# Attention half of a one-layer tower: PSUM banks by stage, new orders for every engine, expert choice in three batches, a new opening

### What is the reference?

```python
emb = word_e + seg_e + posi_e + modal_e + delay_e + age_e + npi_e   # delay_e, age_e: sin(tau * w + b)
h = layer_norm(emb, ln_gamma, ln_beta, 1e-12)
# attention on _layernorm(h)
qkv = x @ qkv_w.T + qkv_b
q = rms_norm(q, q_norm_w)
k = rms_norm(k, k_norm_w)
w = softmax(einsum('bhnd,bhmd->bhnm', q, k) * scale)
h = h + (einsum('bhnm,bhmd->bhnd', w, v) as rows) @ proj_w.T + proj_b
# experts on _layernorm(h)
normed = rms(x) * ln_w
probs = softmax(normed @ w_router)
expert_idx = argmax(probs)
priority = cumsum(onehot(expert_idx), axis=1)
keep = onehot * (priority <= 64)
out_e = relu(normed @ wi[e]) @ wo[e]      # for the kept tokens of each expert
h = h + x + max(probs) * where(routed, out_e, normed)
```

### Which lines change?

All eight banks are one tensor now. Three banks hold the scores, of one sequence at a time; one (`psum_t`) takes the transposed input, v and one transposed operand, two (`psum_q`) q and k of each sequence, two (`psum_m`) the rest. The engines' orders are written by turns in which three pairs are in work at once (`t - 1`, `t - 2`, `t - 3`); the loops are written out. The guard scores and the scores contract over 32 rows where they contracted over 16 (the added rows are zeros). The choice of the expert keeps in each pair only the maximum and its mask; the index, the one-hot, the counts and the slots are made in three batches of 8, 6 and 2 sequences. The 16 list writes of POOL follow each batch. In the opening the sine embeddings go by pairs over three groups of banks and four buffers, the tables of the first four sequences are gathered into buffers of their own without adding, and added by DVE; the ids are prepared in fewer instructions; TensorE has ten bfloat16 matmuls ahead of its first work; ScalarE loads the sine table before its first work. SyncE stores a row before its output and loads expert 13 earlier. The expert half is as before.

```diff
--- before.py
+++ after.py
...
-WAVE = 4
+BATCHES = ((0, 8), (8, 6), (14, 2))
...
-        psum = [ctx.enter_context(nc.psum_tensor(f"psum{u}", [P, 4, 512], F32)) for u in range(2)]
-        psum_s = [psum[u][:, 0:3, :] for u in range(2)]
-        psum_m = [psum[u][:, 3, :] for u in range(2)]
+        banks = ctx.enter_context(nc.psum_tensor("psum", [P, 8, 512], F32))
+        psum = [banks[:, 4 * u:4 * u + 4, :] for u in range(2)]
+        psum_s = banks[:, 0:3, :]
+        psum_t = banks[:, 3, :]
+        psum_q = [banks[:, 4 + u, :] for u in range(2)]
+        psum_m = [banks[:, 6 + u, :] for u in range(2)]
...
+            def gather_plain(i):
+
+                for k in range(4):
+                    if k == 3 and i == 0:
...
-                            out=h_all[:, n * D:(n + 1) * D], out_offset=None, in_=tables[k],
+                            out=terms[i][:, k, u, :], out_offset=None, in_=tables[k],
                             in_offset=bass.IndirectOffsetOnAxis(ap=ids[:, n, k:k + 1], axis=0),
-                            compute_op=ALU.add,
-                        ).then_inc(sem(f"gathered{n}"), 16)
+                        ).then_inc(gathered(n), 16)
+
+            def gather(i, k):
+
+                for u, n in seqs(i):
+                    if k == 0:
+                        pool.wait_ge(sem("timed"), i + 1)
+                    else:
+                        pool.wait_ge(gathered(n), landed(n) + 16 * k)
+                    G.indirect_dma_start(
+                        out=h_all[:, n * D:(n + 1) * D], out_offset=None, in_=tables[k],
+                        in_offset=bass.IndirectOffsetOnAxis(ap=ids[:, n, k:k + 1], axis=0),
+                        compute_op=ALU.add,
+                    ).then_inc(gathered(n), 16)
 
...
+            def pool_turn(t):
+                if live(t - 3):
+                    p3(t - 3)
+                if 2 <= t and live(t):
+                    p1(t)
+                if t in (2, 4):
+                    gather(t + 2, 0)
+                    gather(t + 3, 0)
+                if t in (3, 5):
+                    gather(t + 1, 2)
+                    gather(t + 2, 2)
+                if 2 <= t and live(t):
+                    p2(t)
+                if t in (2, 4):
+                    gather(t + 2, 1)
+                    gather(t + 3, 1)
+                if t in (3, 5):
+                    gather(t + 1, 3)
+                    gather(t + 2, 3)
+                if t == 8:
+                    enlist(0)
+                if t == 10:
+                    enlist(1)
 
             pool.wait_ge(sem("g"), 3)
...
+            gather_plain(0)
+            gather_plain(1)
+            p1(0)
+            p2(0)
+            gather(2, 0)
+            gather(3, 0)
+            p1(1)
+            p2(1)
+            for k in range(1, 4):
+                gather(2, k)
+                gather(3, k)
+            turns(pool_turn)
+            enlist(2)
...
+            def plain_rows(i):
+
+                x = terms[i]
...
+                for k in (0, 2):
+                    V.tensor_tensor(x[:, k, :, :], x[:, k, :, :], x[:, k + 1, :, :], ALU.add).then_inc(sem("plain"), 1)
+                h = h_all[:, 2 * i * D:2 * (i + 1) * D].rearrange("p (u d) -> p u d", u=2)
+                dve.wait_ge(sem("timed"), i + 1)
+                for k in range(2):
+                    dve.wait_ge(sem("plain"), 4 * i + k + 1)
+                    dve.wait_ge(sem("plain"), 4 * i + 2 + k)
+                    V.tensor_tensor(h, h, x[:, 2 * k, :, :], ALU.add).then_inc(sem("plain"), 1)
...
+            def cm(i):
 
...
+                    V.tensor_scalar(eq[:, n, :], psum_m[u][:, LG:LG + NE], cols(small[u], TOP, 1), None, ALU.is_equal).then_inc(sem("eq"), 1)
...
+            def first_of(b):
+
+                first, count = BATCHES[b]
+                key, best = rank_a[:, 0:count, :], rank_max[:, 0:count]
+                dve.wait_ge(sem("eq"), first + count)
+                freed(dve, sem("p_place"), b)
+                rank_step(V.tensor_tensor(key, eq[:, first:first + count, :], rev_iota[:, :].unsqueeze(1).broadcast_to([P, count, NE]), ALU.mult))
+                rank_step(V.tensor_reduce(best, key, AX, ALU.max))
+                V.tensor_tensor(chosen[:, 0:count, :], key, best.unsqueeze(2).broadcast_to([P, count, NE]), ALU.is_equal).then_inc(sem("chosen"), 1)
...
+            def place(b):
+
+                first, count = BATCHES[b]
+                a, c, best, at, split, col = rank_a[:, 0:count, :], rank_b[:, 0:count, :], rank_max[:, 0:count], rank_at[:, 0:count], rank_split[:, 0:count], rank_col[:, 0:count]
+                prio, tot = (psum_m[1][:, k * P:k * P + count * NE].rearrange("p (n e) -> p n e", e=NE) for k in range(2))
+                dve.wait_ge(sem("p_place"), b + 1)
+                dve.wait_ge(sem("chosen"), b + 1)
+                rank_step(V.tensor_scalar(a, prio, float(CAP), BIG, ALU.is_gt, ALU.mult))
+                for k in range(count):
+                    n = first + k
+                    dve.wait_ge(sem("bases"), n + 1)
+                    to = bases[:, n + 1, :] if n + 1 < NSEQ else total[:, :]
+                    V.scalar_tensor_tensor(to, tot[:, k, :], float(CAP), bases[:, n, :], ALU.min, ALU.add).then_inc(sem("bases"), 1)
+                rank_step(V.tensor_tensor(a, a, prio, ALU.add))
...
+                rank_step(V.tensor_tensor(a, a, bases[:, first:first + count, :], ALU.add))
+                rank_step(V.tensor_tensor(a, a, chosen[:, 0:count, :], ALU.mult))
+                rank_step(V.tensor_reduce(at, a, AX, ALU.add))
...
+                V.tensor_scalar(slots[:, first:first + count], at, float(SPLIT * NE - NLISTS), None, ALU.add).then_inc(sem("slots"), 1)
...
+            def dve_turn(t):
+                if live(t - 1) and t > 1:
+                    ed(t - 1)
+                if live(t - 3):
+                    od(t - 3, 1)
+                if live(t - 1) and t > 1:
+                    st2(t - 1)
+                if live(t - 2):
+                    gd(t - 2, 0)
+                if live(t - 1) and t > 1:
+                    sh2(t - 1)
+                if live(t - 3):
+                    rs(t - 3, 0)
+                    rs(t - 3, 1)
+                    st3(t - 3)
+                    nm3(t - 3)
+                    v3(t - 3)
+                if live(t) and t > 1:
+                    es(t)
+                if live(t - 3):
+                    sc3(t - 3)
+                if live(t - 2):
+                    gd(t - 2, 1)
+                if live(t - 3):
+                    cm(t - 3)
+                    if t - 3 in (3, 6, 7):
+                        first_of(batch_of(2 * (t - 3)))
+                if live(t - 1):
+                    sqr(t - 1, 0)
+                if live(t - 3):
+                    cc(t - 3)
+                    un(t - 3)
+                if live(t - 1):
+                    sqr(t - 1, 1)
+                    hn(t - 1)
+                if t - 3 in (3, 6, 7):
+                    place(batch_of(2 * (t - 3)))
+                if live(t - 1):
+                    mu(t - 1, 0)
+                if live(t - 2):
+                    od(t - 2, 0)
+                if live(t - 1):
+                    mu(t - 1, 1)
+                if t == 1:
+                    es(1)
+
...
+            def gs(i, u):
+
+                pe.wait_ge(sem(f"kT{u}"), i + 1)
+                pe.wait_ge(sem(f"qT{u}"), i + 1)
+                if u == 0:
+                    freed(pe, sem("probs1"), i)
+                else:
+                    pe.wait_ge(sem("probs0"), i + 1)
                 for h in range(HEADS):
                     c, g = divmod(h, GROUPS)
-                    rows_ = slice(g * HPAD, g * HPAD + HD)
-                    last = T.matmul(psum_s[u][:, g, c * P:(c + 1) * P], qT[u][rows_, c * P:(c + 1) * P],
+                    rows_ = slice(g * HPAD, (g + 1) * HPAD)
+                    last = T.matmul(psum_s[:, g, c * P:(c + 1) * P], qT[u][rows_, c * P:(c + 1) * P],
                                     kT[u][rows_, c * P:(c + 1) * P], start=True, stop=True)
-                last.then_inc(sem("p_guard"), 1)
...
+                if u == 1:
+                    for b, (first, count) in enumerate(BATCHES):
+                        if first + count == 2 * i:
+                            place(b)
+                            pe.wait_ge(sem("bases"), first + count + 1)
+                            pe.wait_ge(sem("rank"), RANK_STEPS * b + 5)
...
-            def turn_pair(i):
-                if live(i):
-                    attend(i, 0)
-                    attend(i, 1)
-                    turn_pv(i, 0)
-                    turn_pv(i, 1)
-                if live(i + 1):
-                    turn_qk(i + 1, 0)
-                if live(i):
-                    turn_o(i, 0)
-                    turn_o(i, 1)
-                    project(i, 0)
-                    project(i, 1)
-                if live(i + 1):
-                    turn_qk(i + 1, 1)
```

(218 more changed lines are left out.)

757 lines of the change are left out of this document (354 added, 403 removed).

### What does the profiler show before the change?

How to read it: one execution, slowest core, us unless ns; L and a number is a source line. 1 busy time by engine, 2 the same in 40 slices (tenths; PEclk the granted TensorE clock), 3 DMA queues, 4 the chain that set the end, 5 groups by cost and what they waited for, 6 DMA issues and landing times.

```text
span 491.9 us, 8635 instructions
## 1 busy us (share of the span) xinstructions
PE 366.5 (74%) x3104; PEld 249.1 (51%) x3104; DVE 259.3 (53%) x905; ACT 164.5 (33%) x307; POOL 224.9 (46%) x190
## 2 busy tenths in 40 slices
PE   5740366969879698796987967510899999999991
PEld 2320245557566575665756656310365556556550
DVE  6334144084664847648465364476165655665630
ACT  0441123354253542535425344200233333333330
POOL 1178747627367273671011110213366666667520
PEclk9999996595785957759577595755799999999996
DMA  2033493303624435344040070797111112112200
GB/s 69 27 48 49 86 266 49 49 2 48 149 36 73 115 47 130 61 70 117 1 143 5 25 216 2 207 297 184 51 45 50 46 49 66 45 43 57 58 5 1
DMA packets 39482, 37.96 MB, mean 77 GB/s; under 512 B 6214, under 2 KB 37683, under 8 KB 39438
## 3 DMA queue, kind: packets, MB, share of 16 engines
q1 hardware_dynamic: 25680, 24.20, 17.6%
q0 software_dynamic: 13184, 12.63, 15.1%
q10 hardware_dynamic: 576, 0.59, 0.4%
HBM read 30.97 MB, written 7.21 MB: 78 GB/s over the span
## 4 chain that ended last, share of the span: by engine, by line
PE 56%; DVE 19%; DMA 9%; issue 6%; POOL 4%; ACT 3%; POOLq 0%; ACTq 0%
PE psum L1182 10%; PE psum L1161 7%; PE psum L984 7%; PE psum L985 6%; PE psum L1034 6%; PE psum L1138 4%; PE psum L1166 4%; DVE guard L730 3%; PE psum L1173 2%; PE psum L978 2%; DMA weights<-in_posi_table,ids 2%; POOL weights L344 2%; DMA weights<-in_word_table,ids 2%; DMA weights<-in_npi_table,ids 2%; POOL small L358 2%
## 5 line engine op out<-in xcount | busy, mean ns | idle before, releaser
L931 DVE COPY shared<-weights 128x1152 f32 x96 | 69.6, 767 | 19.7 <-issue 10.5
L415 POOL DMA_INDIRECT tower_out<-shared,oidx x24 | 36.6, 1527 | 43.4 <-DVE shared L945 43.1
L1182 PE MATMUL psum<-shared 128*64 128x192 f32 x576 | 52.1, 330 | 0.9 <-ACT shared L580 0.9
L984 PE MATMUL psum<-shared,weights 96*128 96x192 f32 (+1 forms) x96 | 48.4, 600 | 3.6 <-ACT weights L464 3.6
L1182 PEld LDWEIGHTS psum<-shared 128*64 128x64 f32 x576 | 39.2, 137 | 19.4 <-issue 13.8
L985 PE MATMUL psum<-shared,weights 97*128 97x192 f32 (+1 forms) x96 | 45.2, 566 | 0.0
L369 POOL DMA_INDIRECT expert_lists<-tok_col,slot_i x16 | 16.7, 1043 | 61.5 <-DVE slot_i L842 59.1
L353 POOL TENSOR_TENSOR small<-small,mhalf 128x2 f32<-128x2 f32 x16 | 16.9, 1059 | 49.0 <-DVE small L676 49.0
L1161 PE MATMUL psum<-shared 128*64 128x384 f32 x192 | 37.6, 514 | 2.2 <-ACT shared L572 2.1
L344 POOL DMA_INDIRECT weights<-in_word_table,ids x16 | 25.4, 1590 | 23.5 <-DVE weights L659 20.0
L945 DVE SCALAR_TENSOR_TENSOR shared<-psum,shared 128x192 f32<-128x192 f32 x24 | 10.0, 418 | 48.9 <-PE psum L1182 48.9
(11 more groups left out here) (169 smaller groups left out, 728.5 us busy)
## 6 DMA issues: line engine op xcount, KB each, us to landing
weights<-in_wo SPq DMA_DIRECT2D x16, 576.0 KB, 6.7
weights<-in_wi SPq DMA_DIRECT2D x32, 192.0 KB, 4.8
weights<-in_wi SPq DMA_DIRECT2D x32, 96.0 KB, 5.3
token_rows<-shared SPq DMA_DIRECT2D x14, 192.5 KB
tower_out<-shared SPq DMA_DIRECT2D x14, 96.0 KB
token_rows<-shared ACTq DMA_DIRECT2D x2, 192.5 KB, 8.0
blk_token<-expert_lists,blk_entry POOLq DMA_INDIRECT x24
shared<-token_rows,blk_token POOLq DMA_INDIRECT x24, 3.3
```

The source lines that it names most:

```text
L415: G.indirect_dma_start(out=out, out_offset=bass.IndirectOffsetOnAxis(ap=oidx[q % 2][:, :], axis=0), in_=res[q % 2], in_offset=None, bounds ...
L931: V.tensor_copy(w_now[q % 2][k][:, lo:hi], weights[:, bass.ds(at[k] + lo, hi - lo)]).then_inc(sem(("wi_now", "wo_now")[part]), 1)
L984: T.matmul(dst, xt[0:HALF, 0:P], w[0:HALF, 0, start:start + width], start=True, stop=False)
L1182: last = T.matmul(psum[q % 2][k * BT:(k + 1) * BT, 3, 0:D], hidT[:, c * P + k * BT:c * P + (k + 1) * BT], w_now[q % 2][k][:, WI_COLS + c * ...
```

### What were the times without the change?

| | |
|---|---|
| time, median of 3 runs | 494.11 us (489.0 to 494.72) |
| the profiled execution | 493.64 us, span 491.9 us |
| busy share of the span | PE 74%, DVE 53%, PEld 51%, POOL 46%, ACT 33% |
| mean granted clock of TensorE | 0.818 |

### What did the forecast say?

The prediction took TensorE to bound a pair, partly through its clock and waits for the guard and normalized q and k. It summed 494 - 45 - 20 + 8 - 5 = 432 us, said 430 us, range 405 to 462 us.

### Faster or slower?

The kernel now needs 10.2% less time.

The changed kernel takes 442.11 us (median of 10 runs, 439.99 to 445.34), against 493.78 us in the same series for the kernel before: ratio 0.898, 95% interval 0.894 to 0.901. The profiled execution has a span of 439.3 us and a mean granted clock of 0.757 (before: 0.818).

What follows compares the result with a forecast made beforehand.

Steps and rivals of the forecast that it cites:

- the opening: Start until TensorE turns the first normalized input at 56.62 us: plain gathers and sines by pairs save about 20 us.
- Seven periods of the pairs: Between guard scores of successive pairs: about 31 us each falls to 24.5 us, seven times 6.4 giving 45 us.
- the step from the first input to the first guard scores: The fill between the opening and the first guard scores, 18 us, shrinks by some 5 us.
- the hand-over to the experts: After the last logits at 320.6 us: hand-over and experts together, 171 us, hardly touched and left alone.
- the wait for the third pair: VectorE waits in the third turn for tables POOL gathers after the second pair's powers: perhaps 8 us given back.
- The first part: In each period of the pairs: without waits for the guard and normalized q and k, about 4.5 us less.
- The second part: In each period of the pairs: a denser TensorE keeps more clock, estimated at another 2 us less.
- The experts: End of the kernel, first expert block at 345.0 us: within the last part of 171 us, left alone.
- The serial loop: Chain input, q/k, norm, turn, guard serial per pair: at 34 us, periods give 21 us more, about 505 us; slower: 0.03.

### Why was the prediction right in direction and nearly in size, and which term was off?

**Outcome.** The forecast was 430 us in a range of 405 to 462 us; the kernel takes 442.1 us, down from 493.8 us. The main cause of the gain is idle time of TensorE that went, above all in the opening: the first normalized input reaches TensorE at 32.0 us where it came at 56.6 us, and that is 24.6 of the 52.6 us by which the profiled span fell. Seven periods of the pairs gave 17.4 us, the step from the first input to the first guard scores 4.0 us, the hand-over to the experts 5.8 us. TensorE's busy time over the span fell by only 6.7 us (366.5 to 359.8). That the forecast came within some 12 us is in part luck. The periods, with the wait for the third pair in them, gave 17.4 us where 37 were forecast; the opening, the step to the first guard scores and the last two stages gave 35.2 us where 25 were.

**The opening (forecast 20 us less, measured 24.6).** The forecast named plain gathers and sines by pairs, and let the first input follow a last sine matmul at 34 us. That matmul now ends at 24.5 us, and the first input comes 7.6 us after it. With the first four sequences gathered by adding again, all else as changed, the first input comes at 53.3 us and the kernel takes 459.8 us: in this order of POOL the plain gathers carry 17.7 us of the whole gain. They do so twice. A plain gather holds POOL for 0.95 us, an adding one for 1.55 us; and plain ones await neither the sines nor the landing of the one before. The sines by pairs were not tried alone.

**The wait for the third pair (forecast 8 us given back, measured 12.8).** It is there: TensorE waits 12.8 us for the guard until 72 us, behind VectorE, which waits for the third pair's gathers on POOL. With these gathers put ahead of those of the fourth pair and of the second pair's powers the kernel takes 433.9 us, 8.2 us less; the wait is then 9.5 us and the first period 5.2 us shorter, and the rest was gained in later periods. A reorder of one queue thus still has a gain in this kernel that the change left.

**Periods (forecast 24.5 us each, measured 27.2 us in the ordinary ones): the step that failed.** The forecast took 4.5 us from each period for waits and 2 us for a higher clock. The first part was right in kind and 1.1 us too large: the idle time of TensorE in a period fell from 4.8 to 1.4 us. The cover of the guard is real: with nothing put between the second guard scores and the guard, the waits return (29.4 us in all, against 14.2) and the kernel takes 454.2 us, 12.1 us more, in part through 5.9 us of waits for a ScalarE copy that this order brings. The second part was wrong. The granted clock of a period was 0.72 before and is 0.69 after. A denser TensorE did not keep its clock, and the term of 2 us was worth nothing. What the clock holds is far more than 2 us: the same 237 matmuls take 18.98 us in the one period that ran wholly at 1.00, and 27.2 us at 0.69.

**What the clock does, and what stays open of it.** In four turns the granted clock goes from 1.00 to 0.50 right after an idle gap of 1.1 to 1.2 us, in which TensorE waits for the exponential of the first sequence; three score banks serve both sequences, so the second cannot start without it. Then it stays at 0.50 for about 17 us in three of the turns, though TensorE is busy all that time, and for 24 us in the fourth. In these four turns POOL gathers tables, and the exponential starts 0.9 to 1.0 us after it could. Without these gathers (the tables of eight sequences left out) it starts in time, no idle gap from 86 to 151 us is longer than 0.74 us, three periods in a row take 18.98 us at clock 1.00, and the kernel takes 409.0 us. So leaving these gathers out is worth 33 us, and the full clock comes with it.

That the one gap is the link between the two is not shown. With the gathers kept and the gap filled by five matmuls that compute nothing, the clock fell only around the next idle time, a 2.0 us wait for the guard, and the kernel took 438.3 us. But with the third pair's gathers first and the same gap of 1.0 to 1.1 us left open, the clock stayed at 1.00 for another 2.9 to 6.4 us. The kernel before idled 1.5 us until 133.0 us with its clock at 1.00 from 129.5 to 142 us, and fell after a wait of 2.5 us. And without the gathers in the turns it fell once after idle times of at most 0.74 us, in an execution of 414.1 us where the other three took 406.5 to 409.3 us. So no single gap tells when the clock falls; few and short waits went with a clock that stayed up.

The Trainium skill, page "TensorE: Matmul & The Clock Gate", section "HAM oscillation — how this bites in real kernels", describes a kernel whose waits throttle the engine anew, so that the work after them starts slow. The trace of the changed kernel agrees in that, with 1.00 before and 0.50 after the gap at 119 us; the trace with the third pair's gathers first does not, with 1.00 on both sides of the same gap at 113 us. The same page of the Trainium skill says in "Part 1: The HAM clock gate (the "warmup" mystery)" that activity releases the throttle; here TensorE was busy without a pause from 121 to 136 us at 0.50, and the measurement decides.

**The rest.** The three batches and the new hand-over, left out of the forecast's sum, gave 5.8 us between the last guard scores and the experts; TensorE's wait there for the rows of the first block fell from 21.8 to 17.6 us. This part was not tried alone. The experts, 146.9 and 146.1 us, are as forecast. That the scores contract over 32 rows does not explain the clock: over 16 rows two periods are 27.3 and 27.4 us again and the kernel takes 446.1 us, a ratio of 0.904 whose interval overlaps that of the change. The serial loop that was named as the strongest way to a slower kernel did not come about: a period of 18.98 us at full clock leaves no room for a chain of 34 us.

**What else stays open.** Why ScalarE starts the exponential 0.9 us late while POOL gathers. The trace puts the wait down to the scores, which had been done; the runs show that it goes when the gathers go. The traces show one thing more: in the four turns the scores are done 0.3 to 0.4 us after POOL began a gather of 1.55 us, and the exponential starts 1.31 to 1.36 us after that beginning, so shortly before the gather's end. A gather alone does not delay it: at 52.87 us it starts in time, 0.64 us after one began. With nothing put between the second guard scores and the guard it is as late (0.9 to 1.0 us), though TensorE does not wait for it there. The warm-up matmuls and the early table load were not tried alone.

### What carries over to other kernels?

Price a denser TensorE by two figures of its own trace, a period at 0.72 and one at 1.00, and do not assume that fewer waits bring the clock. Before you blame one wait for a fall, look whether the same wait stands in another trace, or in another turn, with the clock still at 1.00. Put first what feeds the first tile: a plain gather into a buffer of its own and an add on an idle engine beat a chain of adding gathers (0.95 against 1.55 us of issue each, and no landings to await). When a bank group is shared between two tiles, count what its release hangs on, here an exponential of 1.45 us.

### What did the runs show of the hardware?

In the ordinary periods the granted clock stays at 0.50 for about 17 us once it has fallen, before and after the change, with TensorE busy for nearly all of it (15.0 of 15.0 us from 121 to 136 us after, 6.64 of 7.00 us from 150 to 157 us before). In the variants the low stretches differ: 7, 10 and 14 us in three periods with the gap filled, 10, 14 and 10 us with the third pair's gathers first.

A ScalarE instruction whose input was ready started 0.9 to 1.0 us late while POOL was in a gather: the exponential did so in four turns of the changed kernel, and in none of these turns with their gathers left out (0.03 to 0.04 us).

In the opening of the kernel before, the windows show a clock of 1.00, but two q/k matmuls of 384 columns take 1.65 us there, as long as in the opening of the changed kernel, where the windows show about 0.6, and 0.89 us for two at 1.00 later on. The first pair shows what the durations say, and the clock of the first stretch is better read from them:

```profile
57.71 1.65 PE L984 MATMUL psum<-shared,weights 96*128 96x384 f32 x2 [0.46 <-ACT weights L464]
```

```profile
33.75 1.65 PE L1158 MATMUL psum<-shared,weights 96*128 96x384 f32 x2 [0.67 <-ACT weights L542]
...
226.76 0.89 PE L1158 MATMUL psum<-shared,weights 96*128 96x384 f32 x2
```

So the mean clocks of the two kernels, 0.818 and 0.757, cannot be set against each other; those of the periods can. Nor do mean clocks order executions of one kernel: the changed kernel took 441.7 us at a mean of 0.819 and 442.2 us at 0.761.
